# Norm and routing operations of VectorE written as scalar-tensor-tensor instructions in an attention and routed-expert kernel

### What is the reference?

```python
def attention(x, W):                       # x already normalised
    q, k, v = split(x @ W, 3)
    s = triu(q @ k.T)                      # divided by sqrt(1)
    s = where(s == 0, -9e15, s)
    return softmax(s) @ v

def experts(x, ...):                       # x already normalised, rows as tokens
    macro = sigmoid(x @ macro_w)           # 4 groups, the best one is taken
    mv, mi = top_1(macro);  mv = mv / (mv + 1e-9)
    micro = sigmoid(x @ micro_w)           # both experts of each group
    uv = micro / (sum(micro) + 1e-9)
    w = one_hot(mi) * mv * uv
    h = silu(x @ gate_w) * (x @ up_w)
    return sum over experts of w * (h @ down_w)

x = x + attention(layernorm(x), W)
x = x + experts(layernorm(x), ...)
```

### What was edited?

Thirteen source lines that were tensor-scalar or tensor-tensor instructions of VectorE become scalar-tensor-tensor instructions. The values are the same: a multiplication by 1.0 stands in for the unused first operation, and adding a positive number is followed by a maximum with the number itself. The constant factor 1/512 comes from a new tile. One product with four axes is written as two with three.

```diff
--- before.py
+++ after.py
@@ -90,6 +90,7 @@
         before = sb("before", [P, P], F16)
         ones = sb("ones", [P, P], F16)
         halfneg = sb("halfneg", [P, NT])
+        share = sb("share", [P, NT])
         prefer = sb("prefer", [P, NT, G])
         padrow = sb("padrow", [P, RW])
         wqkv = sb("wqkv", [P, 3 * D])
@@ -419,6 +420,7 @@
                                     pattern=[[-1, P]], channel_multiplier=1).then_inc(consts, 1)
             nc.gpsimd.memset(ones[:, :], 1.0)
             nc.gpsimd.memset(halfneg[:, :], -0.5)
+            nc.gpsimd.memset(share[:, :], 1.0 / S)
             for g in range(G):
                 nc.gpsimd.memset(prefer[:, :, g], float(G - g))
 
@@ -679,6 +681,12 @@
         @block.vector
         def _(dve):
 
+            def plain(out, a, b, op):
+                return nc.vector.scalar_tensor_tensor(out=out, in0=a, scalar=1.0, in1=b, op0=ALU.mult, op1=op)
+
+            def raised(out, a, by):
+                return nc.vector.scalar_tensor_tensor(out=out, in0=a, scalar=by, in1=a, op0=ALU.add, op1=ALU.max)
+
             def position_of_pick(n):
                 dve.wait_ge(pos_ready, n.count(1, 1))
                 nc.vector.tensor_tensor(posm[:, :, :], ps_pos, pick[n.buf][:, :, :], ALU.mult).then_inc(place_step, 1)
@@ -711,8 +719,8 @@
                 dve.wait_ge(s_masked, n.count(NT, NT))
                 if n.has(R1):
                     dve.wait_ge(resid_step, (n - R1).count(RES, 1))
-                nc.vector.tensor_scalar(u512[n.buf][:, :], negmax[n.buf][:, :], ALL_MASKED, 1.0 / S, ALU.is_gt,
-                                        ALU.mult).then_inc(masked_found, 1)
+                nc.vector.scalar_tensor_tensor(out=u512[n.buf][:, :], in0=negmax[n.buf][:, :], scalar=ALL_MASKED,
+                                               in1=share[:, :], op0=ALU.is_gt, op1=ALU.mult).then_inc(masked_found, 1)
 
 
             def count_batch(n):
@@ -723,7 +731,7 @@
 
             def add_count(n):
                 dve.wait_ge(counted, n.count(COUNT, 1))
-                nc.vector.tensor_tensor(carry[(n + 1).buf][:, :], carry[n.buf][:, :], four[:, :], ALU.add).then_inc(counted, 1)
+                plain(carry[(n + 1).buf][:, :], carry[n.buf][:, :], four[:, :], ALU.add).then_inc(counted, 1)
 
 
             def stats1(n, i):
@@ -746,8 +754,10 @@
                     dve.wait_ge(rstd2, n.count(RSTD2, RSTD2))
                     if n.has(R1):
                         dve.wait_ge(x2T_ready, (n - R1).count(1, 1))
-                nc.vector.tensor_scalar(xn2[n.buf][:, i, :], row[n.buf][:, i, 0:D], row[n.buf][:, i, NEGMEAN:NEGMEAN + 1],
-                                        row[n.buf][:, i, RSTD:RSTD + 1], ALU.add, ALU.mult).then_inc(ln2_norm, 1)
+                nc.vector.scalar_tensor_tensor(out=xn2[n.buf][:, i, :], in0=row[n.buf][:, i, 0:D],
+                                               scalar=row[n.buf][:, i, NEGMEAN:NEGMEAN + 1],
+                                               in1=row[n.buf][:, i, RSTD:RSTD + 1].to_broadcast([P, D]),
+                                               op0=ALU.add, op1=ALU.mult).then_inc(ln2_norm, 1)
 
 
             def softmax_reciprocal(n):
@@ -764,7 +774,7 @@
                     dve.wait_ge(scattered[n.buf], (n - R1).round * 16 * NT + 16 * NT)
                 end_waits(dve)
                 ids = row[n.buf][:, :, TOKEN].bitcast(I32)
-                nc.vector.tensor_scalar(ids, ids, float(R1 * S), None, ALU.add).then_inc(tokens_noted, 1)
+                raised(ids, ids, float(R1 * S)).then_inc(tokens_noted, 1)
 
             def new_x(n, i):
                 if i == 0:
@@ -792,7 +802,7 @@
 
             def sigmoid_denominator(n):
                 dve.wait_ge(exp_done, n.count(1, 1))
-                nc.vector.tensor_scalar(elog1[:, :, :], elog[:, :, :], 1.0, None, ALU.add).then_inc(route, 1)
+                raised(elog1[:, :, :], elog[:, :, :], 1.0).then_inc(route, 1)
 
             def sigmoid(n):
                 dve.wait_ge(route, n.count(ROUTE, 1))
@@ -805,12 +815,11 @@
 
             def groups_at_top(n):
                 dve.wait_ge(route, n.count(ROUTE, 3))
-                nc.vector.tensor_tensor(istop[:, :, :], sig[:, :, 0:G], top[:, :, None].to_broadcast([P, NT, G]),
-                                        ALU.is_equal).then_inc(route, 1)
+                plain(istop[:, :, :], sig[:, :, 0:G], top[:, :, None].to_broadcast([P, NT, G]), ALU.is_equal).then_inc(route, 1)
 
             def rank_groups(n):
                 dve.wait_ge(route, n.count(ROUTE, 4))
-                nc.vector.tensor_tensor(rank[:, :, :], istop[:, :, :], prefer[:, :, :], ALU.mult).then_inc(route, 1)
+                plain(rank[:, :, :], istop[:, :, :], prefer[:, :, :], ALU.mult).then_inc(route, 1)
 
             def top_rank(n):
                 dve.wait_ge(route, n.count(ROUTE, 5))
@@ -818,16 +827,16 @@
 
             def pick_group(n):
                 dve.wait_ge(route, n.count(ROUTE, 6))
-                nc.vector.tensor_tensor(pick[n.buf][:, :, :], rank[:, :, :],
-                                        toprank[:, :, None].to_broadcast([P, NT, G]), ALU.is_equal).then_inc(route, 1)
+                plain(pick[n.buf][:, :, :], rank[:, :, :], toprank[:, :, None].to_broadcast([P, NT, G]), ALU.is_equal).then_inc(route, 1)
 
 
             def micro_of_pick(n):
                 dve.wait_ge(route, n.count(ROUTE, 7))
-                nc.vector.tensor_tensor(micro[:, :, :, :], sig[:, :, G:NL].rearrange("p i (g e) -> p i g e", e=EPG),
-                                        pick[n.buf][:, :, :, None].to_broadcast([P, NT, G, EPG]),
-                                        ALU.mult).then_inc(route, 1)
-                nc.vector.tensor_scalar(tope[:, :], top[:, :], TOP_EPS, None, ALU.add).then_inc(route, 1)
+                for e in range(EPG):
+                    last = plain(micro[:, :, :, e], sig[:, :, G:NL].rearrange("p i (g e) -> p i g e", e=EPG)[:, :, :, e],
+                                 pick[n.buf][:, :, :], ALU.mult)
+                last.then_inc(route, 1)
+                raised(tope[:, :], top[:, :], TOP_EPS).then_inc(route, 1)
 
             def micro_scores(n):
                 dve.wait_ge(route, n.count(ROUTE, 9))
@@ -836,7 +845,7 @@
 
             def micro_sum(n):
                 dve.wait_ge(route, n.count(ROUTE, 10))
-                nc.vector.tensor_tensor(msum[:, :], msel[:, :, 0], msel[:, :, 1], ALU.add).then_inc(route, 1)
+                plain(msum[:, :], msel[:, :, 0], msel[:, :, 1], ALU.add).then_inc(route, 1)
 
             def weight_denominator(n):
                 dve.wait_ge(route, n.count(ROUTE, 11))
@@ -849,12 +858,11 @@
 
             def weight_factor(n):
                 dve.wait_ge(route, n.count(ROUTE, 13))
-                nc.vector.tensor_tensor(wtop[:, :], wrec[:, :], top[:, :], ALU.mult).then_inc(route, 1)
+                plain(wtop[:, :], wrec[:, :], top[:, :], ALU.mult).then_inc(route, 1)
 
             def weights(n):
                 dve.wait_ge(route, n.count(ROUTE, 14))
-                nc.vector.tensor_tensor(row[n.buf][:, :, WGT:WGT + EPG], msel[:, :, :],
-                                        wtop[:, :, None].to_broadcast([P, NT, EPG]), ALU.mult).then_inc(route, 1)
+                plain(row[n.buf][:, :, WGT:WGT + EPG], msel[:, :, :], wtop[:, :, None].to_broadcast([P, NT, EPG]), ALU.mult).then_inc(route, 1)
 
             def lower_weights(g):
                 dve.wait_ge(wh_done, 2 * g + 1)
```

### What does the profiler show before the change?

One profiled execution on the slowest core, in us unless ns is written; L12 is line 12 of the kernel. 1 busy time (PEld: TensorE's weight loads), 2 busy tenths in 40 slices (PEclk: granted clock), 3 DMA queues, 4 the chain that ended last, 5 costly groups with the idle time before them and its releaser, 6 DMA issues. The chain is left out here.

```text
span 461.5 us, 10197 instructions
## 1 busy us (share of the span) xinstructions
PE 383.5 (83%) x2287; PEld 296.6 (64%) x2288; DVE 350.5 (76%) x1383; ACT 234.7 (51%) x585; POOL 253.1 (55%) x376
## 2 busy tenths in 40 slices
PE   2786878888598788886779788999999999999980
PEld 1354566556376556654558666888888878887870
DVE  3468889999779999999767856777676777676760
ACT  3576666666467677654256333444444444444430
POOL 6145357777766777666743656455444455354531
PEclk9989989999889999999789999999999999999995
DMA  9811111222212211100210211111111121111100
GB/s 248 242 47 48 32 41 57 69 66 66 72 47 70 70 42 48 42 26 18 56 38 19 61 48 49 47 48 50 35 47 47 54 59 50 38 43 43 37 23 6
DMA packets 36885, 25.96 MB, mean 56 GB/s; under 512 B 4711, under 2 KB 34792, under 8 KB 36848
## 3 DMA queue, kind: packets, MB, share of 16 engines
q1 hardware_dynamic: 31840, 16.69, 13.5%
q0 software_dynamic: 4192, 8.66, 5.5%
q10 hardware_dynamic: 816, 0.20, 0.3%
HBM read 16.40 MB, written 9.33 MB: 56 GB/s over the span
## 5 line engine op out<-in xcount | busy, mean ns | idle before, releaser
L518 POOL DMA_INDIRECT out_dram<-outb,rowin x67 | 67.3, 1005 | 106.4 <-DVE outb L1127 83.9
L468 POOL DMA_INDIRECT sorted_rows<-row,place x64 | 63.2, 988 | 45.1 <-issue 28.2
L1108 DVE TENSOR_TENSOR hl<-bank,hh 128x512 fp32r<-128x512 f32 x67 | 46.3, 691 | 48.3 <-ACT hh L669 48.0
L1357 PE MATMUL bank<-wds,hh 128*128 x268 | 73.6, 326 | 1.0 <-DVE outb L1127 1.0
L1306 PE MATMUL bank<-wguh,yh 128*128 x134 | 65.0, 485 | 0.0
L563 ACT ACTIVATE probs<-negs,negmax 128x512 f32<-128x512 f32 (+1 forms) x64 | 35.9, 561 | 46.9 <-DVE negmax L705 45.1
L1116 DVE SCALAR_TENSOR_TENSOR hid<-act_g,rowin,bank 128x256 f32<-128x256 f32 x134 | 57.8, 473 | 2.1 <-PE bank L1308 2.0
L658 ACT ACTIVATE yh<-bank 128x128 fp32r<-128x128 f32 x67 | 18.6, 277 | 79.2 <-PE bank L1319 79.2
L663 ACT ACTIVATE act_g<-bank 128x512 f32<-128x512 f32 x67 | 40.0, 598 | 33.9 <-PE bank L1308 33.9
L1185 PE MATMUL bank<-probsT,xn 128*128 128x512 f32 (+3 forms) x128 | 47.0, 473 | 11.9 <-ACT probsT L570 11.7
L1357 PEld LDWEIGHTS bank<-wds,hh 128*128 128x128 f32 x268 | 51.7, 193 | 4.2 <-issue 1.2
(11 more groups left out here) (159 smaller groups left out, 881.0 us busy)
## 6 DMA issues: line engine op xcount, KB each, us to landing
rowin<-sorted_rows SPq DMA_DIRECT2D x67, 68.0 KB, 1.8
xin<-in_L_attn_x_dram SPq DMA_DIRECT2D x16, 256.0 KB, 3.0
xres<-in_L_attn_x_dram SPq DMA_DIRECT2D x16, 256.0 KB, 2.9
out_dram<-outb,rowin POOLq DMA_INDIRECT x67, 2.3
wgu<-in_L_ffn_gate_w_dram SPq DMA_DIRECT2D x4, 256.0 KB, 6.1
wgu<-in_L_ffn_up_w_dram SPq DMA_DIRECT2D x4, 256.0 KB, 6.0
wd<-in_L_ffn_down_w_dram SPq DMA_DIRECT2D x4, 256.0 KB, 6.1
sorted_rows<-row,place POOLq DMA_INDIRECT x64, 2.3
```

The source lines that it names most:

```text
L468: nc.gpsimd.indirect_dma_start(out=scratch, out_offset=bass.IndirectOffsetOnAxis(ap=place[n.buf][:, i:i + 1], axis=0), in_=row[n.buf][:, i ...
L518: nc.gpsimd.indirect_dma_start(out=out_d.rearrange("b s d -> (b s) d"), out_offset=bass.IndirectOffsetOnAxis(ap=rowin[s.buf][:, TOKEN:TOKE ...
L1108: nc.vector.tensor_tensor(hl[n.buf % 2][:, :], ps_ht[:, :], hh[n.buf % 2][:, :].bitcast(F32), ALU.subtract).then_inc(hl_done, 1)
L1357: last = nc.tensor.matmul(ps_out[:, 0:2 * D], hi, wdc, start=c == 0, stop=c == NC - 1)
```

### How fast was the old version?

| | before |
|---|---|
| median of 3 runs | 463.76 us |
| the profiled execution's own time | 463.38 us |
| its span | 461.5 us |
| PE busy | 383.5 us (83%) |
| VectorE (DVE) busy | 350.5 us (76%), 1383 instructions |
| ScalarE (ACT) busy | 234.7 us (51%) |
| GpSimd (POOL) busy | 253.1 us (55%) |
| VectorE busy in 50 to 200 us | 136.3 of 150 us |
| PE busy in 50 to 200 us | 122.0 of 150 us |
| PE busy in 300 to 461 us | 147.9 of 161 us |

### What did the forecast say?

The prediction took VectorE and GpSimd holding each other up to bound the attention phase, with the expert phase unchanged. With the waits staying, it added 1 us for partly hidden extra work to 463.8, giving 464.8 us, range 450 to 467 us.

### What happened to the run time?

Run time went up by 0.7%.

The changed kernel takes 466.58 us (median of 15 runs, 464.46 to 468.49); the kernel before, run beside it, 463.76 us (460.74 to 465.41). The ratio is 1.007, with a 95% interval of 1.005 to 1.009. The profiled execution of the changed kernel has a span of 464.9 us.

The account below looks back on a forecast made before the run.

Parts of the forecast that it names:

- The waits stay: VectorE beside GpSimd, attention phase: changed instructions, all with two SBUF inputs, are still held; waits estimated at 1.85 us a period.
- The rival, 452 us: Attention phase: scalar-tensor-tensor runs beside GpSimd, about half of 24 us comes off; faster by over 0.5% had chance 0.38.
- The extra instruction, at most 2.4 us of work: VectorE, attention phase: one more small instruction a batch, 16 x 0.15 = 2.4 us at most, part of it hidden.
- the 1 us for a norm that comes after the wait: VectorE: extra instruction and 0.33 us of norm after the wait in some periods, partly hidden; 1 us added in all.
- The form of the norm had no term: VectorE's norm as scalar-tensor-tensor: the prediction listed no cost for the new form by itself.
- slower by over 0.5%: Whole kernel: the outcome of a time more than 0.5% above that before the change, given chance 0.17.

### Why was the prediction right that the waits stay and wrong on what the change costs?

**The main cause.** In each batch GpSimd runs two residual operations over 128x512, of 1.03 and about 1.3 us, and a norm or one of the small operations that VectorE starts beside one of them is held, with the exception told in the last section: it does not end before the operation does. The scalar-tensor-tensor instructions are held as the old ones were, and the change moved which instruction is held. Before, in the late batches (from about 163 us on) the two holds fell on two norms, whose 0.26 us of work each vanished in them. After, the first norm comes out 0.06 us later (1.13 us held against 1.07) and one more small product follows, so that in four of five late batches the second hold falls on an addition over four columns (1.23 us), and three norms instead of two run after it. To the end of the place sums, on which GpSimd's next scatter waits, that is 2.63 instead of 2.41 us, and the period is 12.46 instead of 12.21 us. In three of the four early batches (71 to 122 us) the addition was caught before the change already; there the products, or the group pick and a norm, took its place, with 2.73 or 3.0 us instead of 2.6. Over the attention phase that is 172.11 against 169.93 us. With all instructions of the changed kernel kept and only the two products and the addition moved ahead of the first norm, the kernel took 463.9 us, ratio to before 1.0017 (0.9996 to 1.0038), against 1.007 (1.005 to 1.009) without the move. With the norm alone put back to tensor-scalar in the changed kernel it was 464.55 us, ratio 1.001 (0.9985 to 1.0035).

**The waits stay: right.** The prediction took it that instructions with two inputs in SBUF are held whatever their opcode. After the change a held norm took 1.13 us beside 0.34 undisturbed, the group pick up to 1.08, the small addition up to 1.23. The Trainium skill, page "SBUF — State Buffer", section "Who interferes with whom", says that a VectorE instruction with two SBUF inputs contends with a GpSimd instruction that reads SBUF. By that rule the new form escapes nothing, and this trace agrees with its 1.13 us.

**The rival, 452 us: did not happen.** It needed scalar-tensor-tensor to run beside GpSimd. Two periods got shorter, 15.13 us against 15.56 and 12.95 against 13.31. In the second of them the kernel before had its pick caught by the second operation (1.29 us) where the changed kernel has it caught by the first; what shortened the other is not shown. The late periods of 12.05 us came with the changed order, in which norms are still held.

**The extra instruction, at most 2.4 us of work: right as a bound.** The pair of products takes 0.25 us where the single one took 0.18, so the work is 0.07 us a batch, 1.1 us in all sixteen. What it costs more is what it shifts.

**The step that failed: the 1 us for a norm that comes after the wait.** The prediction named the effect, a different instruction held so that a norm's work comes after the wait, and allowed it "in some periods", with part of it hidden, for 1 us in all; the medians differ by 2.8 us, and 2.2 us stand in the periods of the traces. In four of the five late periods the small addition had taken a norm's place, and in the fifth the pick had, for 62.69 - 61.14 = 1.55 us; the four early ones lost 51.33 - 50.20 = 1.13 us, and the others gave back about 0.5 us. In the late batches little was hidden: the place sums came later and the rest of the period stayed at 9.77 to 9.84 us in both kernels. The direction was right, but "slower by over 0.5%" had the smallest of the three chances, 0.17.

**The form of the norm had no term: wrong.** The prediction counted an instruction that is added and one that is held, and let the new form cost nothing by itself. With only the norm in the new form, and no instruction added, the kernel was slower: ratio 1.0032 (1.0001 to 1.0062) in twelve runs and 1.0078 (1.0046 to 1.0111) in six, and 62.30 and 62.34 us instead of 61.14 for the five late periods. Over all 64 norms the two forms have nearly the same median (338 ns before, 341 after); behind a hold they differ by 0.06 us, and the gap between GpSimd's two operations in which the small ones have to start is about 0.15 us.

**A second effect that was not foreseen.** In five periods of the changed kernel the norm that the second hold catches is the first of its batch, so that three norms are left again, and it is 3.0 us from the end of the hold to the place sums. In four of these GpSimd's first operation had started before the group pick was done and held it (0.59 us in the batch at 188 us). It gave, for instance, 12.80 us for one late period. The kernel before has one like it, at 71 us, with 2.83 us.

**What stays open.** With the product split alone the kernel took 464.35 us, ratio 1.0047 (1.0025 to 1.0069), although the four last periods of its trace are like those of before and the sum of all periods, 169.36 us, is no longer than before. With the split and every other line but the norm changed, the ratio was 1.0010 (0.9985 to 1.0035), although the sum in its trace is 171.35 us. The intervals meet; how much of the 0.7% the extra product has by itself, between 0.1 and 0.5%, isn't settled, and single traces don't follow the medians that closely. The shares of norm and product also don't add up, since either can put the addition into the hold.

TensorE's clock is a rival for a part of it. The changed kernel's fifteen executions had a mean granted clock of 0.946 of full speed, and those of the kernel before, beside the later runs, 0.957 and 0.955. The periods do not follow it: with the product split alone the granted clock was 0.92 in 165 to 225 us and the last four periods were 12.24 to 12.30 us, beside 0.97 and 12.19 to 12.28 us before. In the expert phase it can matter: the trace in which the stretch behind the last period is longest, 240.7 us instead of 237.2, has a granted clock of 0.61 instead of 0.77 in 225 to 240 us and 0.91 instead of 1.00 in 280 to 300 us. Whether the change lowers the clock, and how much of the 2.8 us that makes, no run here shows.

### What carries over to other kernels?

Here a changed opcode did not free a VectorE instruction from GpSimd while it still read SBUF beside it. Where one engine is held by another in every period, ask which instruction falls into the hold: a long one loses little of its own work there (a norm's 0.26 us), a short one pushes the long one behind it. A lower mean duration of a group need not be a gain: the norm's fell from 529 to 486 ns because 11 of 64 were held after the change and 15 before, and more of them were left for later.

### What did the runs show of the hardware that was not expected?

A held tensor-scalar over 128x128 ended 0.06 us earlier than a held scalar-tensor-tensor (1.07 and 1.13 us from the same start, 0.05 us behind GpSimd's operation), though their medians, 338 and 341 ns, are nearly the same. An addition over four columns with one SBUF input is held as long as one with two (1.26 and 1.25 us, both begun 0.03 us after GpSimd's operation). Whether it is held hangs on hundredths of a microsecond: starting 0.03 us after GpSimd's operation it was held with one product ahead of it, and with two it got through (0.15 us), in either form, while GpSimd's operation took 1.31 to 1.32 us instead of 1.26 to 1.27. Why the second product lets it through is not shown.
